# Window attention of a four-stage block: one exponential per image, probabilities turned unnormalised in 64x64 blocks, division in the residual addition

**Trace summary.** The page is one execution under the profiler, slowest core; times in us unless marked ns, Lnnn a source line. Parts: engine busy times, 40 slices in busy tenths (PEclk is TensorE's granted clock), DMA queues, the critical chain, the costliest instruction groups (busy, mean ns, idle before and its releaser), DMA issues.

```text
span 627.3 us, 8826 instructions
## 1 busy us (share of the span) xinstructions
PE 442.9 (71%) x2612; PEld 340.2 (54%) x2612; DVE 331.9 (53%) x1350; ACT 302.2 (48%) x754; POOL 284.6 (45%) x308
## 2 busy tenths in 40 slices
PE   3637769798696885967956831206999999999063
PEld 3424656657565574555742721203878777878053
DVE  3344658978687787796867353301332323332174
ACT  4435586965867777668643332102333434343033
POOL 6010121358377474683745737370444466445400
PEclk9867768887687877977765555556999999999655
DMA  3079700112011031110000000003133332120397
GB/s 90 3 265 405 313 1 1 34 36 70 6 39 60 26 96 51 35 36 12 24 10 7 6 2 11 3 1 112 43 111 112 110 119 76 72 64 39 136 398 298
DMA packets 23587, 52.29 MB, mean 83 GB/s; under 512 B 6482, under 2 KB 11684, under 8 KB 23545
## 3 DMA queue, kind: packets, MB, share of 16 engines
q1 hardware_dynamic: 15736, 36.91, 16.7%
q0 software_dynamic: 6656, 10.69, 4.9%
q10 hardware_dynamic: 1152, 4.19, 1.6%
HBM read 23.11 MB, written 31.88 MB: 88 GB/s over the span
## 4 chain that ended last, share of the span: by engine, by line
PE 37%; ACT 17%; DVE 12%; POOL 12%; issue 9%; DMA 6%; SPq 5%; POOLq 0%; ACTq 0%; DVEq 0%
POOL slots L446 7%; PE fb L847 6%; PE misc L858 5%; PE md L847 5%; PE gx L858 5%; SPq L370 4%; PE fb L720 4%; ACT y L545 3%; ACT yn L545 3%; ACT xn L545 3%; DMA out<-xfT 3%; PE md L771 3%; PE md L776 2%; ACT h L602 2%; POOL rrs L437 2%
## 5 line engine op out<-in xcount | busy, mean ns | idle before, releaser
L446 POOL DMA_INDIRECT slots<-xr,slot x128 | 136.9, 1069 | 111.6 <-DVE slot L1112 63.7
L517 POOL DMA_INDIRECT pair<-yo,dest x80 | 78.7, 984 | 85.7 <-DVE yo L1151 64.7
L651 ACT ACTIVATE he<-fb,b1c 128x512 f32<-128x512 f32 (+1 forms) x48 | 29.2, 616 | 111.8 <-PE fb L847 111.8
L787 PE MATMUL misc<-y,mean_w 128*128 128x128 f32 x128 | 29.3, 422 | 32.3 <-ACT y L545 32.3
L699 PE MATMUL fa<-ident,xn 128*128 128x128 f32 x96 | 20.3, 359 | 41.5 <-ACT xn L545 19.8
L602 ACT ACTIVATE h<-md 82x512 f32<-82x512 f32 x64 | 36.1, 589 | 26.7 <-PE md L771 26.6
L787 PEld LDWEIGHTS misc<-y,mean_w 128*128 128x128 f32 x128 | 27.4, 326 | 33.2 <-ACT y L545 33.2
L776 PEld LDWEIGHTS md<-w3n,h 82*128 82x128 f32 x256 | 36.0, 227 | 13.2 <-ACT h L602 13.2
L776 PE MATMUL md<-w3n,h 82*128 82x2 f32 x256 | 36.7, 278 | 5.5 <-ACT h L602 5.5
L858 PEld LDWEIGHTS gx<-w,he 128*128 128x128 f32 x320 | 37.6, 192 | 4.0 <-issue 3.6
L858 PEld LDWEIGHTS misc<-w,he 128*128 128x128 f32 x320 | 37.5, 192 | 3.6 <-issue 3.1
(11 more groups left out here) (217 smaller groups left out, 997.2 us busy)
## 6 DMA issues: line engine op xcount, KB each, us to landing
pair<-zero SPq DMA_DIRECT2D x16, 512.0 KB, 9.9
slots<-empty SPq DMA_DIRECT2D x8, 660.0 KB, 8.0
g<-slots SPq DMA_DIRECT2D x8, 660.0 KB, 5.3
xin<-in_x SPq DMA_DIRECT2D x8, 512.0 KB, 3.6
w<-in_w SPq DMA_DIRECT2D x16, 256.0 KB, 3.1
slots<-xr,slot POOLq DMA_INDIRECT x128, 2.3
out<-xin ACTq DMA_DIRECT2D x4, 512.0 KB, 4.8
out<-xfT ACTq DMA_DIRECT2D x4, 512.0 KB, 5.0
```

What stands on the lines that cost most here:

```text
L446: pool.indirect_dma_start(out=slots_d.ap(), out_offset=bass.IndirectOffsetOnAxis(ap=slot[b % 2][:, k, j:j + 1], axis=0), in_=xr[b % 2][:, ...
L517: pool.indirect_dma_start(out=pair_d.ap(), out_offset=bass.IndirectOffsetOnAxis(ap=dest[par][:, t:t + 1], axis=0), in_=yo[par][:, t, :], i ...
L651: act.activation(he[q % 2][:, f, 0:n], first_ps[f][:, 0:n], ACT.Gelu, bias=b1c[:, bass.ds((2 * i + par) * FC + f, 1)]).then_inc(s["gelu_do ...
L787: last = pe.matmul(yrow_ps, mean_w[:], y[:, j, :], start=(j == 0), stop=(j == TI - 1))
```

**Starting point.**

| | before |
|---|---|
| median of 3 runs | 625.28 us |
| profiled execution: its own time | 629.11 us |
| profiled execution: span | 627.3 us |
| granted TensorE clock, mean | 0.772 |
| TensorE busy (matmuls) | 442.9 us, 71% |
| VectorE busy | 331.9 us, 53% |
| ScalarE busy | 302.2 us, 48% |
| GpSimd busy | 284.6 us, 45% |

**Task.**

```python
def _L0_conv_ref(x, wq, bq, wk, bk, wv, bv, wo, bo):     # WS = 8: windows of 8x8 pixels, 64 tokens
    q = _split_windows(_proj(x, wq, bq))                 # x is (8, 128, 32, 32)
    k = _split_windows(_proj(x, wk, bk))
    v = _split_windows(_proj(x, wv, bv))
    attn = jnp.einsum('nqc,nkc->nqk', q, k) / jnp.sqrt(jnp.asarray(c, x.dtype))
    attn = jax.nn.softmax(attn, axis=-1)
    out = jnp.einsum('nqk,nkc->nqc', attn, v)
    out = _merge_windows(out, b, c, h, w)
    return _proj(out, wo, bo)
...
# x = x + attention(norm(x)); x = x + nibble(norm(x)), a small gated pipeline;
# x = x + gate(norm(x)), a channel gate from the image's mean;
# x = x + moe(norm(x)), top 2 of 8 experts with capacity 1280
```

**Modification.** The scores are shifted by their row maximum in a VectorE subtraction that writes them to a new SBUF buffer, `s_raw`, and ScalarE takes one exponential over all of it. The row sums are a VectorE reduction. The exponentials are turned as they are, in 64x64 blocks, by products with the identity into one PSUM bank, and copied by one ScalarE operation; the product with v runs in blocks of 64 rows and 64 columns. The residual addition becomes eight fused operations that multiply by the reciprocal of the sum and add. The buffer `probs` and its zeroing go; two buffers of the last pass take other places. Semaphore `sums_done` takes the place of `probs_ready`.

```diff
@@ -190,12 +190,12 @@
         q_sb = sb("q_sb", [P, PIX])
         v_sb = sb("v_sb", [P, TI, P])
         smax = sb("smax", [P, TI])
-        nmax = sb("nmax", [P, TI])
         ssum = sb("ssum", [P, TI])
         srec = sb("srec", [P, TI])
         s_sb = sb("s_sb", [P, TI, WT])
-        probs = sb("probs", [P, TI, P])
+        s_raw = sb("s_raw", [P, TI, WT])
         pT = sb("pT", [P, PIX])
+        pT_win = pT[:, 0:TI * WT].rearrange("p (j q) -> p j q", q=WT)
 
         bst = sb("bst", [P, TI, 6])
         bmv = sb("bmv", [P, TI, 2])
@@ -228,6 +228,7 @@
         vals = sb("vals", [P, TI, NF])
         opc_part = [sb(f"opc_part{s}", [P, TI, 2], BF16) for s in range(2)]
         opc_left = sb("opc_left", [P, TI, 2])
+        feat_rows = sb("feat_rows", [P, TI, P])
         feat = sb("feat", [P, TI, PARTS, GROUP])
         featT = sb("featT", [PARTS * GROUP, PIX], BF16)
         h1 = sb("h1", [HID, 4, HALF])
@@ -275,9 +276,9 @@
         yo = [sb(f"yo{i}", [P, ET, P]) for i in range(2)]
 
         as_tiles = lambda buf: buf[:].rearrange("p (t c) -> p t c", c=P)
-        yl = [[as_tiles(q_sb), as_tiles(xw)], [as_tiles(xnT), as_tiles(pT)], [yn[:], y[:]], [as_tiles(zero), probs[:]]]
+        yl = [[as_tiles(q_sb), as_tiles(xw)], [as_tiles(xnT), as_tiles(pT)], [yn[:], y[:]], [as_tiles(zero), xn[:]]]
         AHEAD = len(yl)
-        o_sb = [xn, v_sb]
+        o_sb = [feat_rows, v_sb]
         oT = [xin, xfT]
 
 
@@ -472,7 +473,6 @@
 
             pool.iota(keyrow[:, 0, :], pattern=[[WS, 2], [WW, WS], [1, WS]], base=0, channel_multiplier=0, **exact)
             pool.iota(keyrow[:, 1, :], pattern=[[WS, 2], [WW, WS], [1, WS]], base=2 * WS, channel_multiplier=0, **exact)
-            pool.memset(probs[:], 0.0)
             pool.memset(vals[:], 1.0)
             pool.memset(feat[:], 0.0)
             pool.memset(ones_b[:], 1.0)
@@ -572,16 +572,15 @@
                         act.wait_ge(s["q_done"], 2 * b + h + 1)
                         act.activation(half(q_sb, h), fb[h][:], ACT.Identity, bias=bqk[:]).then_inc(s["q_saved"], 1)
                 elif step == "exp":
+                    used(act, "p_turned", b)
+                    used(act, "sums_done", b)
                     act.wait_ge(s["shifted"], b + 1)
-                    for j in range(TI):
-                        last = act.activation(s_sb[:, j, :], fb[0][:, j * WT:(j + 1) * WT], ACT.Exp, scale=SCALE,
-                                              bias=nmax[:, j:j + 1], accum_out=ssum[:, j:j + 1])
-                    last.then_inc(s["exp_done"], 1)
+                    act.activation(s_sb[:], s_raw[:], ACT.Exp, scale=SCALE).then_inc(s["exp_done"], 1)
                 elif step == "turn_p":
                     used(act, "av_done", 2 * b)
-                    for h in range(2):
-                        act.wait_ge(s["p_turned"], 2 * b + h + 1)
-                        act.activation(half(pT, h), fa[h][:], ACT.Copy).then_inc(s["pT_saved"], 1)
+                    act.wait_ge(s["p_turned"], b + 1)
+                    act.activation(pT_win, fa[0][:].rearrange("p (j q) -> p j q", q=WT), ACT.Copy
+                                   ).then_inc(s["pT_saved"], 1)
 
             def nibble(step, b):
                 if step == "scale":
@@ -702,7 +701,7 @@
             def attend(step, b):
                 if step == "turn_x":
                     pe.wait_ge(s["x_windowed"], b + 1)
-                    used(pe, "pT_saved", 2 * b)
+                    used(pe, "pT_saved", b)
                     for h in range(2):
                         turn(fa[h], lambda t: xw[:, (h * HT + t) * P:(h * HT + t + 1) * P], "x_turned")
                 elif step == "turn_xn":
@@ -735,17 +734,24 @@
                                              xnT[:, cols], start=True, stop=True)
                     last.then_inc(s["scores_done"], 1)
                 elif step == "turn_p":
-                    pe.wait_ge(s["probs_ready"], b + 1)
-                    for h in range(2):
-                        pe.wait_ge(s["v_saved"], 2 * b + h + 1)
-                        turn(fa[h], lambda t: probs[:, h * HT + t, :], "p_turned")
+                    pe.wait_ge(s["exp_done"], b + 1)
+                    pe.wait_ge(s["v_saved"], 2 * b + 1)
+                    for j in range(TI):
+                        for w in range(2):
+                            own = slice(w * WT, (w + 1) * WT)
+                            last = pe.matmul(fa[0][own, j * WT:(j + 1) * WT], s_sb[own, j, :], ident[own, own],
+                                             start=True, stop=True)
+                    last.then_inc(s["p_turned"], 1)
                 elif step == "pv":
-                    for h in range(2):
-                        pe.wait_ge(s["pT_saved"], 2 * b + h + 1)
+                    pe.wait_ge(s["pT_saved"], b + 1)
+                    pe.wait_ge(s["shifted"], b + 1)
+                    pe.wait_ge(s["v_saved"], 2 * b + 2)
+                    for h in range(2):
                         for t in range(HT):
-                            j = h * HT + t
-                            last = pe.matmul(fb[h][:, t * P:(t + 1) * P], pT[:, j * P:(j + 1) * P], v_sb[:, j, :],
-                                             start=True, stop=True)
+                            for w in range(2):
+                                own = slice(w * WT, (w + 1) * WT)
+                                last = pe.matmul(fb[h][own, t * P:(t + 1) * P], pT_win[own, h * HT + t, :],
+                                                 v_sb[own, h * HT + t, :], start=True, stop=True)
                         last.then_inc(s["av_done"], 1)
 
             def nibble(step, b):
@@ -976,23 +982,23 @@
 
                     scores = fb[0][:].rearrange("p (j k) -> p j k", k=WT)
                     dve.wait_ge(s["scores_done"], b + 1)
+                    used(dve, "exp_done", b)
                     link(dve.tensor_reduce(smax[:], scores, X, ALU.max))
-                    dve.tensor_scalar(nmax[:], smax[:], -SCALE, None, ALU.mult).then_inc(s["shifted"], 1)
+                    dve.tensor_tensor(s_raw[:], scores, bc(smax[:].unsqueeze(2), [P, TI, WT]), ALU.subtract
+                                      ).then_inc(s["shifted"], 1)
                 elif step == "probs":
                     dve.wait_ge(s["exp_done"], b + 1)
+                    dve.tensor_reduce(ssum[:], s_sb[:], X, ALU.add).then_inc(s["sums_done"], 1)
+                    dve.wait_ge(s["sums_done"], b + 1)
                     link(dve.reciprocal(srec[:], ssum[:]))
-                    used(dve, "p_turned", 2 * b)
-                    for w in range(2):
-                        rows = slice(w * WT, (w + 1) * WT)
-                        last = dve.tensor_tensor(probs[rows, :, w * WT:(w + 1) * WT], s_sb[rows],
-                                                 bc(srec[rows].unsqueeze(2), [WT, TI, WT]), ALU.mult)
-                    last.then_inc(s["probs_ready"], 1)
                 elif step == "add":
                     for h in range(2):
                         dve.wait_ge(s["av_done"], 2 * b + h + 1)
-                        t1 = T[:, bass.ds(b * TI + h * HT, HT), :]
-                        dve.tensor_tensor(t1, t1, fb[h][:].rearrange("p (t c) -> p t c", c=P), ALU.add
-                                          ).then_inc(s["t1_added"], 1)
+                        for t in range(HT):
+                            j = h * HT + t
+                            last = dve.scalar_tensor_tensor(tile(b, j), fb[h][:, t * P:(t + 1) * P], srec[:, j:j + 1],
+                                                            tile(b, j), ALU.mult, ALU.add)
+                        last.then_inc(s["t1_added"], 1)
 
             def nibble(step, b):
                 if step == "norm":
```

More of the change, by code:

```diff
@@ L298, in bass_metaformer @@
               "rstd_f shift_f xn_ready xn_turned xnT_saved q_done v_done q_saved v_saved scores_done shifted "
-              "exp_done probs_ready p_turned pT_saved av_done t1_added var_n rstd_n shift_n var_r rstd_r "
+              "exp_done sums_done p_turned pT_saved av_done t1_added var_n rstd_n shift_n var_r rstd_r "
               "shift_r var_d rstd_d shift_d yn_ready t2_added t3_added feat_ready feat_turned featT_saved "
@@ L737, in attend @@
                 elif step == "turn_p":
-                    pe.wait_ge(s["probs_ready"], b + 1)
-                    for h in range(2):
-                        pe.wait_ge(s["v_saved"], 2 * b + h + 1)
-                        turn(fa[h], lambda t: probs[:, h * HT + t, :], "p_turned")
-                elif step == "pv":
-                    for h in range(2):
-                        pe.wait_ge(s["pT_saved"], 2 * b + h + 1)
+                    pe.wait_ge(s["exp_done"], b + 1)
[6 more added lines that the diff above has]
+                    last.then_inc(s["p_turned"], 1)
+                elif step == "pv":
+                    pe.wait_ge(s["pT_saved"], b + 1)
+                    pe.wait_ge(s["shifted"], b + 1)
```

(9 more changed lines are left out.)

**Outcome.** Run time went up by 1.1%.

The changed kernel takes 632.99 us (median of 7 runs, 630.49 to 633.85) against 625.28 us before: a ratio of 1.0111 with an interval of 1.0079 to 1.0144. Measured again beside other runs of the kernel before it was 1.0096 [1.0063, 1.0130]. So it is about 1% slower, 6 to 8 us.

The account below looks back on a forecast made before the run. The prediction took a ring through several engines, one image in 41 us, to bound the steady image loop. It summed 625.3 + 2.6 (subtraction) + 0.1 (pipeline filling) = 628.0 us, range 621 to 637.

Parts of the forecast that it names:

- The ring bounds the kernel and pays 0.52 us per image through the subtraction: Steady image loop: subtraction of 0.69 us replaces negated maximum of 0.17; 0.52 us in each of five images, 2.6 us.
- its faster case: Scatters' start: shorter exponential and normalisation relieve VectorE, 1 us net per image for five images, 620 us; over 0.5% faster: 0.17.
- The exponential, the sums and the normalisation lie in slack: Image loop: eight exponentials (2.4 us) become one, two 0.69 us normalisations one reduction; not followed at once by the ring.
- The fused additions at 0.31 us each are swallowed behind GpSimd: Image loop: eight replace two of 0.64 us, at most 1.2 us more; statistics end 236.2, GpSimd wants them near 238.8.
- The 32 half-size products take what the 16 whole ones took: TensorE's product with v: about 3.78 us as before, if two blocks run side by side.
- The slower case: TensorE product doubles from 3.78 us, additions delay GpSimd's second power some 2 us per image, near 637; over 0.5% slower: 0.41.
- In the filling of the pipeline the addition costs 0.7 and a saved copy gives 0.6 back: Filling chain: one addition plus 0.7 us, one saved copy of the turned probabilities minus 0.6; 0.1 us enters the sum.

**Why the prediction was right in range and too small in size.**

**The main cause.** The loss of about 1% (6 to 8 us) is made by two parts of the change: the shift form (scores minus maximum written to SBUF, one exponential, sums on VectorE) and the eight fused multiply-and-add operations of the residual addition. With these two alone in the old kernel (probabilities still normalised, a factor of one in the additions) the ratio was 1.0073 [1.0041, 1.0106], against 1.0096 [1.0063, 1.0130] for the whole change beside the same kind of runs. The shift form alone gave 1.0008 [0.9977, 1.0039], the fused additions alone 1.0030 [0.9995, 1.0064], the 64x64 blocks alone 0.9983 [0.9949, 1.0018], blocks with fused additions 0.9997 [0.9973, 1.0021], the moved buffers alone 1.0004 [0.9967, 1.0041]. Leaving the division out of the changed kernel, so that its residual additions are the plain ones, brought it to 1.0020 [0.9989, 1.0050].

These kernels hold every combination of the three parts of the attention (shift form, blocks, fused additions), so each part has four pairs that differ in it. Averaged over its four pairs, by the ratios above, the shift form costs 0.47% (0.08, 0.37, 0.43 and 0.99), the fused additions 0.46% (0.30, 0.14, 0.65 and 0.76) and the blocks -0.04%; that is 2.9, 2.9 and -0.2 us, each with an error of some 0.2 points (1.3 us). This is an estimate: it takes the intervals for independent, and it passes over the moved buffers and the dropped normalisation, which only the kernels with shift form and blocks together have.

**How.** In the middle of the image loop the pace is set by a ring of waits that closes once per image, in about 41 us: the scores on TensorE, maximum and shift on VectorE, the gate's sum and the dispatch statistics, then on GpSimd the power of the dispatch stage, eight scatters and the power of the gate, which ScalarE waits for before it scales the next images. Before that the pipeline fills. Three things are seen in traces. First, the fused additions take 2.07 us on the chain of waits where the plain ones took 1.20 while the pipeline fills, and in each of the five traces of kernels that have them GpSimd's dispatch power of the second image starts 1.6 us or more late (142.68 to 147.40, against 141.10 in the kernel before and up to 141.85 in the four others without). Second, with both parts that lateness is larger than 1.8 us in two of three traces: 1.6, 3.1 and 6.3 us. Much of the excess lies in TensorE's products, which then spend more time at 1.2 GHz: the nibble stage's product with w3 near 103 us took 4.56, 4.86 and 6.53 us on the chain at granted clocks of 0.80, 0.74 and 0.54, and 3.96 to 4.30 in the seven other kernels (0.92 in the one before). Third, the subtraction lengthens the ring's half from GpSimd's gate power to the next dispatch power: in the five traces with the shift form 15 of 20 such halves are 27.5 to 27.9 us, and in the five without none is above 27.45. Where the query product runs at full clock and the half is short, the shortest is 26.3 us with the shift form and 25.7 without. The Trainium skill, in "TensorE: Matmul & The Clock Gate", part 1, says that the array runs at half rate by default and that activity lifts it. The traces agree on the two rates: the same query product took 1.96 us at a granted clock of 1.00 and 3.63 us at 0.53.

**Step by step.** *The ring bounds the kernel and pays 0.52 us per image through the subtraction, 2.6 us in all.* The operation was sized rightly (0.69 for 0.17 us), the half of the ring that holds it grew by 0.43 us, and the 2.9 us that the shift form costs on average over its four pairs are near the 2.6. But the shift form alone measured 1.0008, and in the two first traces the other half, in which GpSimd scatters, shrank by 0.41 us in the same image, since its scatters met fewer of VectorE's operations on SBUF; an image took 41.0 us before and after. The prediction had kept relief beside the scatters for its faster case. Whether it belongs to the shift form is not shown, since kernels without it have scatter stretches as short (12.5 us).

*The exponential, the sums and the normalisation lie in slack.* As forecast: ScalarE lost 18 us of busy time and the kernel was no faster for it. *The fused additions at 0.31 us each are swallowed behind GpSimd.* Right for the middle of the loop, where in the trace the statistics are ready 1.8 us before GpSimd asks, at 0.27 us for each addition.

*The 32 half-size products take what the 16 whole ones took.* Right: 3.68 and 3.78 us, both at a granted clock of 0.50. The slower case that rested on the opposite did not happen.

*In the filling of the pipeline the addition costs 0.7 and a saved copy gives 0.6 back, plus 0.1 in all.* This is the step that failed. The fused additions were priced at 0.1 us net, and over their four pairs they cost 2.9 us. The one addition cost 0.87 us. The copy saved nothing: no copy of the turned probabilities was on this chain before, and one is on it after (0.60 us at 109.73), as the chain then runs through TensorE's blocks. The second dispatch power was 1.6, and in a second trace 3.1, us late. A lateness in the filling was priced as a fixed sum; TensorE's products also fall differently against its clock then, and with shift form and fused additions alone in the old kernel the dispatch power was 6.3 us late, 4.5 more than with the fused additions alone.

*628.0 us, 621 to 637.* The time, 632.99, is inside, and on the side that was forecast, but of the loss only 2.7 us were forecast, and it was 7.7 (6.6 in the second measurement). The range held because it was wide on the slower side, for another reason than the one it gave; that is luck in part. The 620 us that its faster case gave lay just outside the range.

**What stays open.** Each kernel has one traced execution (the changed one two), and the executions of a kernel spread over 3 to 9 us. From the second to the eighth dispatch power the traces took between 234.5 us (blocks and fused additions) and 242.2 (the kernel before), more than the whole loss, so how the mean of 6 to 8 us divides into late filling, ring and first expert is not settled. That the late filling makes the loss is therefore argued from traces; what the times show is which parts make it. Nor is it fully shown that the two parts cost more together than the sum of each alone: 1.0038 by the two ratios, with an error of about 0.0046, against 1.0073 with 0.0033. With the blocks present as well as absent, the surplus is 0.49% on average with an error of some 0.42 points, so it is likely and barely outside its error. The largest single step is that the whole change costs 0.99% more than blocks and fused additions without the shift form (1.0096 over 0.9997, error 0.41), while the shift form costs 0.08% and 0.37% where the fused additions are absent.

**What to carry to other kernels.**

Work taken off an engine that is not on the ring need not be worth anything, as 18 us of ScalarE time were not here; look instead for what the change puts on the first trip through an unfilled pipeline, where nothing is hidden. Splitting one wide VectorE operation into several narrow fused ones costs in that place (2.07 for 1.20 us) even where the steady loop swallows it. And a part that measures as free alone (the shift form, 0.08%) can cost 0.4 to 1% beside another. When executions of one kernel spread by more than the effect, measure the parts in pairs as well as alone, and trust medians over a pair of traces.

**What the runs showed of the hardware that was not expected.**

A GpSimd scatter of 0.97 us takes 1.81, and up to 1.91, when a VectorE addition over 128x1024 with two SBUF inputs runs beside it, enough to move an image by 1.2 us: the stretch of the scatters was 12.5 us in some images and 13.7 in others of one kernel.

The same four instructions of the query product took 1.96 us at a granted clock of 1.00 (2.4 GHz) and up to 3.65 in stretches almost wholly at 1.2 GHz, and the product with w3 3.80 to 6.99 us, the last at a clock of 0.50. Two executions of the changed kernel, 4.3 us apart in their own times (633.24 and 628.94), differ by 2.9 us between the second and the eighth dispatch power, where these products and the scatters lie. It is likely, and not shown, that the spread of 622 to 631 us of the kernel before has the same source.

Products in 64x64 blocks, twice as many, took as long as whole ones: 32 of 64 rows by 128 columns took 3.68 us and 16 of 128 by 128 took 3.78 us, both at a granted clock of 0.50.
